# Two key projections and the first value projection ahead of the first out0, and a new written order on every engine, in a four-stage gated layer kernel

## The chip, the cores and the metric

One Trainium2 chip, 8 NeuronCores, the same program on each; the batch of 32 is split four to a core, and the cores don't talk to each other. The metric is the device time in microseconds of the slowest core.

## What is computed

Four residual steps on x (32 x 128 x 1024) with a context of the same shape. Each starts with a layer norm over the last axis:

```python
x = x + tanh(g_xattn[0]) * L0_xattn(layernorm(x), ctx, ctx)   # linear attention: softmax over q's 16 channels, over k's 1024 positions
x = x + tanh(g_ffn[0])   * L0_ffn(layernorm(x))               # 64 experts of rank 8, the top 16 by a router, weighted
x = x + tanh(g_xattn[1]) * L1_xattn(layernorm(x), ctx)        # q, k, v projections, each position attends to a window of 16
x = x + tanh(g_ffn[1])   * L1_ffn(layernorm(x))               # int8-like gate/up/down with row scales and silu
```

## The kernel before

Each core runs four batches, and each batch passes the four steps. A batch is one tile of 128 partitions x 1024 columns (channel by position), or its transpose in 8 chunks. Nothing is scheduled by a program: every engine has a list of calls written by hand, `step(batch)` or `step(batch, group)`, and semaphores between them. A call that waits holds up all that stands behind it on its engine.

The steps that the text speaks of, in the order of a batch (lines of the kernel before):

- *Step one.* DVE takes the maxima of ctx over positions (`max_k`, L1208) and puts them on a diagonal; PE spreads them over the partitions (`spread_max`, L806); DVE subtracts them from the transposed ctx (`shift_k`, L1219), ACT takes the exponential (`exp_k`, L520), and PE multiplies keys and values (`keys_values`, L814, 8 chunks of 128x129). DVE divides by the sum (`scale_kvs`, L1228/1232). Beside it the mean and variance of x are taken (for batches 0 and 1 on DVE, L1180 to 1185; for 2 and 3 on ACT, `sum_x` and `spread(0, ...)`), POOL does the power -1/2, and ACT the exponential of the query (`exp_q`, L526). PE multiplies (`out0`, L826), DVE normalizes (`norm_out0`) and adds the transposed x (`add_x`, on POOL for batches 2 and 3), PE turns the sum back (`turn_x1`, L833).
- *Step two.* `rank_down` (L863, 8 chunks of 2 x 288 columns: 64 router columns and 512 rank columns), DVE's top 16 (`choose_top`, `choose_gate`), `centre_z` and `gate_z` (L1299), PE's `turn_z` (L787), ACT's copy (L600), and `rank_up` (L880, 8 matmuls of 512 columns). The mean of the rows is taken out later with the column sums of the weights: POOL adds 8 chunks (`add_chunks`, L382, when AwT is there), PE sums over partitions (`sum_columns`, L843), ACT copies (`keep_colsum`, L564). The router's keys are folded first (`router_keys`, L795).
- *Step three.* `project_q`, `project_k`, `project_v` and `project_o` (all L782, 2 matmuls of 512 columns), `scores` (L908 for the window's mask, L912: 64 matmuls of 32x32 a group, 4 groups a batch, each cut in FRONT and BACK), DVE's maximum and subtraction (`shift_scores`), ACT's exponential (`exp_scores`), DVE's sum, POOL's product (`weights`), DVE's transpose, `attend` (L933, again 64 of 32x32 a group), and `add_proj`.
- *Step four.* Scaling by rows, rounding, `turn_whole` (L951), `gate_up` (L962), silu, `inner_down` (L971), `result`.

A float32 matmul leaves two records in the trace, so a group of 64 small ones is 128 records, and `project_k` is 4. PSUM holds two halves of four banks: half_b serves step one and two of batch 0 and steps three and four of batches 0 to 2, half_a the rest. SyncE issues the loads in a written order, and a load that waits for a buffer (`after`) holds up the next ones. `project_k(a)` waits for `norm_out0(a)` before, since it writes to banks that out0 fills:

```python
def project_k(a):
    pe.wait_ge(ctx_loaded[a], 16)
    pe.wait_ge(o0_done, a + 1)
    halves(ps_a[a], 2, wk, ctx_in[a % 2][:, :], k_mm)

def project_v(a):
    pe.wait_ge(zT_done, a + 1)
    halves(ps_a[a], 2, wv, ctx_in[a % 2][:, :], v_mm)
```

## Time and profile before

| what | value |
|---|---|
| three runs | 275.46, 266.93, 269.80 us; median 269.8 |
| the profiled execution | 270.59 us |
| its span on the slowest core (core 6) | 268.8 us |
| spans of the other cores | 262.8 to 265.3 us |
| busy: PE, PE weight load | 214.4, 138.7 us |
| busy: DVE, ACT, POOL | 151.3, 110.9, 75.5 us |
| moved by DMA | 21.48 MB, mean 80 GB/s |

A time is that of the slowest core. The profile is of one execution; its span runs from the first to the last instruction of the core. PE is TensorE, DVE VectorE, ACT ScalarE, POOL GpSimd. In a row of the timeline the bracket at the end gives the idle time of the engine just before and what ended it; "issue" there is idle time for which the profile shows no releaser.

### The profile page before, as it was taken

How to read it: one execution, taken by the hardware profiler on the slowest of the kernel's cores; microseconds unless marked ns; L12 is line 12 of the kernel's file. 1: busy time of each engine (PE TensorE's matmuls, PEld its weight loads, DVE VectorE, ACT ScalarE, POOL GpSimd, SP SyncE). 2: the span in 40 equal slices, each digit the busy share in tenths (PEclk: the TensorE clock that was granted, in tenths of full speed). 3: DMA queues.
4: the chain of work that ended last, by engine and by line, in shares of the span. 5: the costliest groups of instructions: out<-in, count | busy, mean ns of one | idle time of the engine just before them, and what ended most of it. 6: DMA issues, size and time to landing. Idle time of an engine off the chain costs nothing.

```text
span 268.8 us, 10341 instructions; the slowest of 8 cores (262.8 to 268.8 us)
## 1 busy us (share of the span) xinstructions
PE 214.4 (80%) x4748; PEld 138.7 (52%) x4748; DVE 151.3 (56%) x292; ACT 110.9 (41%) x166; POOL 75.5 (28%) x104
## 2 busy tenths in 40 slices
PE   0199999899984996789999997799785569647852
PEld 0099577544573575235685864455554464514411
DVE  0673634314445357626689456962479563465995
ACT  1041335225960443278734384358501220536330
POOL 1000991101033050116305425012163040436203
PEclk9999999999997799599999999799976555975999
DMA  7999999992035002900000000000020000000204
GB/s 154 267 271 334 298 271 165 135 151 83 2 98 143 4 4 62 369 5 2 5 6 2 5 2 2 2 0 5 5 80 5 6 5 2 5 0 4 78 0 156
DMA packets 9307, 21.48 MB, mean 80 GB/s; under 512 B 672, under 2 KB 4896, under 8 KB 8624
## 3 DMA queue, kind: packets, MB, share of 16 engines
q1 hardware_dynamic: 8832, 17.68, 21.5%
q0 software_dynamic: 432, 3.15, 7.9%
q8 instruction: 37, 0.61, 1.0%
q14 instruction: 6, 0.05, 0.1%
HBM read 21.87 MB, written 2.10 MB: 89 GB/s over the span
## 4 chain that ended last, share of the span: by engine, by line
PE 67%; DVE 13%; issue 10%; ACT 5%; DMA 3%; POOL 1%; SPq 0%; DVEq 0%; ACTq 0%; POOLq 0%
PE half_a L863 8%; PE half_a L880 8%; PE half_b L782 7%; PE half_a L782 7%; PE half_b L912 5%; PE half_b L933 5%; PE half_b L863 3%; PE half_b L880 3%; PE half_a L912 3%; DMA rows_x<-in_x 3%; PE half_a L814 2%; PE half_b L962 2%; PE half_a L933 2%; PE half_a L826 2%; PE half_b L814 1%
## 5 line engine op out<-in xcount | busy, mean ns | idle before, releaser
L413 POOL TENSOR_TENSOR probs<-probs,p_rs 128x512 f32<-128x512 f32 x12 | 12.5, 1049 | 43.3 <-DVE p_rs L1328 43.3
L933 PE MATMUL half_b<-pT,v_exp 32*32 32x32 f32 x1536 | 19.4, 204 | 5.2 <-issue 3.6
L933 PEld LDWEIGHTS half_b<-pT,v_exp 32*32 32x32 f32 x1536 | 17.3, 115 | 10.5 <-issue 10.2
L912 PE MATMUL half_b<-k_pad,q_exp 32*32 32x32 f32 x1536 | 18.1, 197 | 5.5 <-issue 5.4
L393 POOL TENSOR_SCALAR ve<-ssq 128x1 f32<-128x1 f32 x14 | 2.7, 192 | 69.1 <-ACT passed L545 68.7
L912 PEld LDWEIGHTS half_b<-k_pad,q_exp 32*32 32x32 f32 x1536 | 15.7, 108 | 12.2 <-issue 12.1
L863 PE MATMUL half_a<-agk,norm_own 128*128 128x288 f32 x64 | 17.0, 411 | 0.0
L545 ACT ACTIVATE passed<-rows_x,nm 128x1024 f32<-128x1024 f32 x14 | 16.1, 1148 | 0.4
L880 PE MATMUL half_a<-bw,query_own 128*128 128x512 f32 x32 | 15.4, 626 | 0.0
L782 PE MATMUL half_a<-ctx_in,const 128*128 128x512 f32 x24 | 13.5, 692 | 0.7 <-ACT query_own L600 0.7
L863 PEld LDWEIGHTS half_a<-agk,norm_own 128*128 128x128 f32 x64 | 11.8, 190 | 3.7 <-issue 1.0
L1340 DVE SCALAR_TENSOR_TENSOR o_sb<-half_b,const,o_sb 128x256 f32<-128x256 f32 x12 | 5.5, 468 | 13.4 <-ACT o_sb L626 13.4
L1307 DVE STREAM_TRANSPOSE v_exp<-v_pad 128x1024 f32<-128x1024 f32 x6 | 7.1, 1222 | 8.7 <-ACT v_pad L605 8.7
L912 PE MATMUL half_a<-k_pad,agk 32*32 32x32 f32 x512 | 7.8, 215 | 5.0 <-issue 5.0
L626 ACT ACTIVATE o_sb<-half_b,const 128x256 f32<-128x256 f32 x12 | 5.6, 470 | 14.8 <-PE half_b L933 14.6
L1317 DVE TENSOR_REDUCE n_max<-half_b 128x16 f32<-128x512 f32 x12 | 8.2, 684 | 6.0 <-PE half_b L912 6.0
L446 POOL TENSOR_TENSOR rows_x<-scaled_down,rows_x 128x512 f32<-128x512 f32 x6 | 7.5, 1268 | 11.8 <-DVE scaled_down L1416 11.8
L1334 DVE STREAM_TRANSPOSE pT<-probs 128x512 f32<-128x512 f32 x12 | 8.2, 697 | 4.3 <-POOL probs L413 4.3
L1326 DVE TENSOR_REDUCE p_sum<-probs 128x16 f32<-128x512 f32 x12 | 8.0, 664 | 4.8 <-ACT probs L619 4.6
L912 PEld LDWEIGHTS half_a<-k_pad,agk 32*32 32x32 f32 x512 | 6.7, 126 | 7.7 <-issue 7.7
L806 PE MATMUL half_b<-k_diag,ones 128*128 128x128 f32 x2 | 0.8, 501 | 12.3 <-DVE k_diag L1213 12.3
L540 ACT ACTIVATE nm<-sums 128x1 f32<-128x1 f32 x14 | 2.8, 200 | 18.1 <-DVE rows_x L1345 17.9
(231 smaller groups left out, 495.3 us busy)
## 6 DMA issues: line engine op xcount, KB each, us to landing
row_const<-in_rows SPq DMA_DIRECT2D x1, 2304.0 KB, 11.9
ctx_in<-in_ctx SPq DMA_DIRECT2D x4, 512.0 KB, 4.1
rows_x<-in_x SPq DMA_DIRECT2D x4, 512.0 KB, 15.2
agk<-in_AwT SPq DMA_DIRECT2D x1, 2048.0 KB, 14.5
bw<-in_BwT SPq DMA_DIRECT2D x1, 2048.0 KB, 20.4
out<-rows_x SPq DMA_DIRECT2D x8, 256.0 KB, 2.0
ctxT_own<-in_ctxT SPq DMA_DIRECT2D x3, 512.0 KB, 10.4
norm_own<-in_xT SPq DMA_DIRECT2D x3, 512.0 KB, 6.4
```

Of the source, the lines that this page charges most:

```text
L413: G.tensor_tensor(w, w, scale.unsqueeze(2).broadcast_to([P, TPB, 2 * HD]), ALU.mult).then_inc(w_done, 1)
L446: G.tensor_tensor(rows_x[c][:, half], scaled_down[h][:, half], rows_x[c][:, half], ALU.add).then_inc(out_ready[h], 1)
L545: A.activation(passed[:, :], rows_x[n][:, :], ACT.Square, bias=nm[i][:, n:n + 1], accum_out=ssq[i][:, n:n + 1]).then_inc(sq_done[i], 1)
L782: mm = nc.tensor.matmul(ps[:, bank + n, :], lhsT, rhs[:, n * HALF:(n + 1) * HALF], start=True, stop=True)
L814: mm = nc.tensor.matmul(ps_a[a][:, 3, 0:P + 1], key_buf[a][:, j * P:(j + 1) * P], ctxT_in[a][:, j, :], start=(j == 0), stop=(j == NCH - 1))
L863: mm = nc.tensor.matmul(routed(a, cols), norm_buf[a][:, j * P:(j + 1) * P], agk[:, j, cols], start=(j == 0), stop=(j == NCH - 1))
L880: mm = nc.tensor.matmul(ps_a[a][:, n, :], zT[a][:, j * P:(j + 1) * P], bw[:, j, n * HALF:(n + 1) * HALF], start=False, stop=(j == NZ - 1), ...
L912: mm = nc.tensor.matmul(ps[c, i * 2 * HD:(i + 1) * 2 * HD], q_exp[b][c, t, :], k_pad[b % 2][c, t * HD:(t + 2) * HD], start=False, stop=(i ...
L933: mm = nc.tensor.matmul(ps[c, i * 2 * HD:(i + 1) * 2 * HD], v_exp[b][c, t, :], pT[b][c, t, :], start=True, stop=True)
L1317: V.tensor_reduce(group(n_max[b // 3], g), s_ps, AX.X, ALU.max, negate=True).then_inc(max_done, 1)
L1326: V.tensor_reduce(group(p_sum[b // 3], g), group(probs[b], g), AX.X, ALU.add).then_inc(psum_done, 1)
L1334: V.transpose(group(pT[b], g).rearrange("p a b -> p (a b)"), group(probs[b], g).rearrange("p a b -> p (a b)"))\
```

## The change

Seven things change in the steps themselves: key projections go to banks 1 and 2, the first value projection too, the waits follow from that, `out0` waits for the copied keys, the constants' preparation is cut in two, `centre_z(0)` waits for the column sums, and `sum_x` writes its pass-through in place. The rest is a new order of the calls on every engine.

```diff
+        v_bank = [1, 2, 2, 2]
...
             def copy_k(a):
-                A.activation(k_pad[a % 2][:, PADL:PADL + T], wide(ps_a[a], 2), ACT.Identity, bias=bias[:, 1:2]).then_inc(k_done, 1)
+                A.activation(k_pad[a % 2][:, PADL:PADL + T], wide(ps_a[a], 1), ACT.Identity, bias=bias[:, 1:2]).then_inc(k_done, 1)
...
             def sum_x(a):
-                A.activation(passed[:, :], rows_x[a][:, :], ACT.Copy, accum_out=sums[0][:, a:a + 1]).then_inc(sum_done[0], 1)
+                A.activation(rows_x[a][:, :], rows_x[a][:, :], ACT.Copy, accum_out=sums[0][:, a:a + 1]).then_inc(sum_done[0], 1)
...
             def out0(a):
-                if a == 1:
-                    pe.wait_ge(gk_done, 1)
+                pe.wait_ge(k_done, a + 1)
+                if a == 0:
+                    pe.wait_ge(v_done, 1)
...
             def sum_columns():
-                pe.wait_ge(k_done, 2)
+                pe.wait_ge(o0_done, 2)
...
             def project_k(a):
                 pe.wait_ge(ctx_loaded[a], 16)
-                pe.wait_ge(o0_done, a + 1)
-                halves(ps_a[a], 2, wk, ctx_in[a % 2][:, :], k_mm)
+                if a < 2:
+                    pe.wait_ge(const_in, 16)
+                else:
+                    pe.wait_ge(v_done, a)
+                    pe.wait_ge(sum_done[2], a)
+                if a == 1:
+                    pe.wait_ge(gk_done, 1)
+                halves(ps_a[a], 1, wk, ctx_in[a % 2][:, :], k_mm)
...
             def project_v(a):
-                pe.wait_ge(zT_done, a + 1)
-                halves(ps_a[a], 2, wv, ctx_in[a % 2][:, :], v_mm)
+                if a == 0:
+                    pe.wait_ge(k_done, 1)
+                else:
+                    pe.wait_ge(zT_done, a + 1)
+                halves(ps_a[a], v_bank[a], wv, ctx_in[a % 2][:, :], v_mm)
...
             def prepare():
                 V.tensor_copy(bias[:, 1:3], bias_in[:, 1:3]).then_inc(scaled, 1)
+
+            def prepare_gates():
                 dve.wait_ge(tanh_done, 1)
...
             def centre_z(a):
+                if a == 0:
+                    dve.wait_ge(colsum_in, 1)
```

SyncE's list of loads before is ctx 1, x 0, ctx 0, router, constants, ctxT 0, gates, ctxT 1, x 1, xT 0, AwT, BwT, bf constants, xT 1, x 3, ctxT 2, x 2, ctx 2, ctx 3, ctxT 3, xT 2, xT 3, rows. Now it is constants, ctx 0, router, ctx 1, gates, ctxT 1, ctxT 0, x 0, x 1, xT 0, AwT, xT 1, ctxT 2, ctx 2, BwT, x 2, x 3, bf constants, xT 2, ctxT 3, ctx 3, xT 3, rows. On DVE the constants and router keys come first, then both maxima, both shifts, the statistics of x 0, the gates, one transpose of values and the scaling of kvs 0, the statistics of x 1, the scaling of kvs 1; each `add_x` stands right behind its `norm_out0`. The turns of PE are shown at three places.

PE at the start, before (ctx_in0 and ctx_in1 are the contexts of batches 0 and 1, half_b serves batch 0):

```order
L806 MATMUL half_b<-k_diag0,ones 128x128
L806 MATMUL half_a<-k_diag1,ones 128x128
L795 MATMUL half_a<-probs0 128x64 x8
L814 MATMUL half_b<-ctxT_own,key_own 128x129 x8
L814 MATMUL half_a<-pT0,xs_up0 128x129 x8
L826 MATMUL half_b<-kvs0,query_own 128x136 x8
L826 MATMUL half_a<-kvs1,scaled_down0 128x136 x8
L782 MATMUL half_b<-ctx_in0,const 128x512 x2
L782 MATMUL half_a<-ctx_in1,const 128x512 x2
L833 MATMUL half_b<-const,norm_own 128x128 x8
L863 MATMUL half_b<-agk,norm_own 128x288 x16
```

and now:

```order
L796 MATMUL half_a<-probs0 128x64 x8
L783 MATMUL half_b<-ctx_in0,const 128x512 x2
L783 MATMUL half_a<-ctx_in1,const 128x512 x2
L807 MATMUL half_b<-k_diag0,ones 128x128
L807 MATMUL half_a<-k_diag1,ones 128x128
L783 MATMUL half_b<-ctx_in0,const 128x512 x2
L815 MATMUL half_b<-ctxT_own,key_own 128x129 x8
L815 MATMUL half_a<-pT0,xs_up0 128x129 x8
L828 MATMUL half_b<-kvs0,query_own 128x136 x8
L828 MATMUL half_a<-kvs1,scaled_down0 128x136 x8
L870 MATMUL half_b<-agk,norm_own 128x288 x6
L835 MATMUL half_b<-const,norm_own 128x128 x8
```

The three projections (ctx_in0, ctx_in1, ctx_in0) have come ahead of keys-values, and both turns of x1 stand inside the first rank-down.

ACT around the copy of batch 2's keys (k_pad0), before; probs0 are the scores of batch 0, in four groups:

```order
L605 ACTIVATE v_pad<-half_a,bias 128x1024
L540 ACTIVATE nm2<-sums2 128x1
L545 ACTIVATE passed,ssq2<-rows_x1,nm2 128x1024
L619 ACTIVATE probs0<-probs0 128x512
L526 ACTIVATE query_own<-rows_x2,nb0,rs0 128x1024
L535 ACTIVATE k_pad0<-half_a,bias 128x1024
L619 ACTIVATE probs0<-probs0 128x512 x2
```

and now:

```order
L606 ACTIVATE v_pad<-half_a,bias 128x1024
L521 ACTIVATE key_own<-key_own 128x1024
L620 ACTIVATE probs0<-probs0 128x512 x2
L541 ACTIVATE nm2<-sums2 128x1
L546 ACTIVATE passed,ssq2<-rows_x1,nm2 128x1024
L620 ACTIVATE probs0<-probs0 128x512
L536 ACTIVATE k_pad0<-half_a,bias 128x1024
```

Three exponentials of scores (probs0) stand ahead of the copy now, where one stood.

PE behind the output projection of batch 0 (o_sb0), before; L787 is the turn of z 2, xn2 the input of the query projection of batch 1:

```order
L782 MATMUL half_b<-o_sb0,const 128x512 x2
L782 MATMUL half_b<-xn2,const 128x512 x2
L787 MATMUL half_a<-const,query_own 128x128 x4
L782 MATMUL half_a<-ctx_in0,const 128x512 x2
L880 MATMUL half_a<-bw,query_own 128x512 x4
L908 MATMUL half_b<-const_bf 128x512
```

and now:

```order
L783 MATMUL half_b<-o_sb0,const 128x512 x2
L788 MATMUL half_a<-const,query_own 128x128 x4
L783 MATMUL half_b<-xn2,const 128x512 x2
L887 MATMUL half_a<-bw,query_own 128x512 x2
L783 MATMUL half_a<-ctx_in0,const 128x512 x2
L918 MATMUL half_b<-const_bf 128x512
```

The turn of z stands ahead of the query projection, and the value projection inside the rank-up.

In the last third of PE's list, `gate_up(0, 1)` goes from between batch 3's out0 and its neighbours to behind `project_q(2)`; `inner_down(0, ...)`, `turn_whole(1, 0)`, `turn_whole(1, 1)` and the whole of `attend(2, 0)` now stand behind `project_q(3)`; `turn_whole(1, 2)` and `inner_down(1, ...)` stand behind `project_o(3)`. The order of what follows `turn_whole(2, 0)` on PE is the same. On ACT `norm3(3)` goes ahead of `round_numbers(2, 1)`; on DVE `result(1, ...)` goes behind `add_proj(3)`.

## Rows read from the trace of the kernel before

**Rows 1.** The cores: span in us, mean granted TensorE clock.
```profile
core 0: 263.0 us, clock 0.906
...
core 6: 268.8 us, clock 0.898
```

**Rows 2.** Timeline of the slowest core, 0 to 60 us: start, us, engine, line, output<-input.
```profile
7.99 1.29 DVE L1180 BATCH_NORM_STATS2 st<-rows_x 128x6 f32<-128x512 f32 x2 [7.99 <-DMA rows_x<-in_x]
...
14.44 3.67 PE L795 MATMUL half_a<-probs 16*128 16x64 f32 x16
...
18.04 3.81 PE L814 MATMUL half_b<-ctxT_own,key_own 128*128 128x129 f32 x16
...
24.14 2.02 PE L826 MATMUL half_b<-kvs,query_own 128*128 128x136 f32 x16
...
28.53 9.73 POOL L382 TENSOR_TENSOR colsum<-colsum,agk 128x576 f32<-128x576 f32 x6
...
31.87 1.04 PE L833 MATMUL half_b<-const,norm_own 128*128 128x128 f32 x8
...
32.75 7.93 PE L863 MATMUL half_b<-agk,norm_own 128*128 128x288 f32 x32
...
41.68 0.64 ACT L564 COPY colsum<-half_a 128x576 f32<-128x576 f32 x1 [5.98 <-PE half_a L843]
...
46.75 0.69 DVE L1299 TENSOR_TENSOR query_own<-query_own,gate 128x512 f32<-128x512 f32 x1
...
51.57 4.56 PE L880 MATMUL half_b<-bw,query_own 128*128 128x512 f32 x10 [0.68 <-ACT query_own L600]
```

**Rows 3.** The page's DMA issues: KB each, us from issue to landing.
```profile
agk<-in_AwT SPq DMA_DIRECT2D x1, 2048.0 KB, 14.5
```

**Rows 4.** Timelines of PE and of ACT on the slowest core, 60 to 120 us.
```profile
69.62 1.29 PE L912 MATMUL half_b<-k_pad,q_exp 32*32 32x32 f32 x128
...
71.16 1.88 PE L782 MATMUL half_a<-ctx_in,const 128*128 128x512 f32 x4
...
86.18 0.96 PE L912 MATMUL half_b<-k_pad,q_exp 32*32 32x32 f32 x54 [3.68 <-issue]
87.07 3.78 PE L782 MATMUL half_a<-ctx_in,const 128*128 128x512 f32 x4
...
90.89 1.11 ACT L535 ACTIVATE k_pad<-half_a,bias 128x1024 f32<-128x1024 f32 x1 [12.76 <-PE half_a L782]
...
107.57 2.95 PE L782 MATMUL half_b<-o_sb,const 128*128 128x512 f32 x4 [1.79 <-DVE o_sb L1340]
111.99 3.58 PE L782 MATMUL half_b<-xn,const 128*128 128x512 f32 x4 [1.48 <-DVE rows_x L1345]
...
116.69 1.98 PE L782 MATMUL half_a<-ctx_in,const 128*128 128x512 f32 x4 [0.67 <-ACT query_own L600]
```

**Rows 5.** Timeline of PE, 160 to 180 us.
```profile
169.80 1.07 PE L787 MATMUL half_a<-const,query_own 128*128 128x128 f32 x4 [2.98 <-DVE query_own L1299]
...
171.81 7.86 PE L880 MATMUL half_a<-bw,query_own 128*128 128x512 f32 x16
```

**Rows 6.** Timeline of PE, the query and output projections of batch 3.
```profile
185.35 1.98 PE L782 MATMUL half_a<-xn,const 128*128 128x512 f32 x4 [0.22 <-ACT xn L569]
...
234.57 3.65 PE L782 MATMUL half_a<-norm_own,const 128*128 128x512 f32 x4 [1.09 <-DVE norm_own L1340]
```

**Rows 7.** Timeline of PE, two stops inside 32x32 score matmuls.
```profile
203.99 0.57 PE L912 MATMUL half_a<-k_pad,agk 32*32 32x32 f32 x26 [1.97 <-issue]
...
207.71 1.44 PE L912 MATMUL half_a<-k_pad,agk 32*32 32x32 f32 x90 [1.03 <-issue]
```

**Rows 8.** Groups of PE, 187.3 to 234.6 us: count | busy us, mean ns | idle before, releaser.
```profile
L912 PE MATMUL half_a<-k_pad,agk 32*32 32x32 f32 x512 | 7.8, 215 | 5.0 <-issue 5.0
...
L962 PE MATMUL half_b<-wg,w_cols 128*128 128x512 bf16 x8 | 1.9, 380 | 0.0
```

**Rows 9.** The page's DMA queues: packets, MB, share of 16 engines.
```profile
q8 instruction: 37, 0.61, 1.0%
```

More of the change, by code:

```diff
@@ L604, in copy_v @@
                 need(act, vT_done, 2 * a)
-                A.activation(v_pad[:, PADL:PADL + T], wide(ps_a[a], 2), ACT.Identity, bias=bias[:, 2:3]).then_inc(v_done, 1)
+                A.activation(v_pad[:, PADL:PADL + T], wide(ps_a[a], v_bank[a]), ACT.Identity, bias=bias[:, 2:3]).then_inc(v_done, 1)
             def copy_q(b):
@@ L1024, in _ @@
             scores(0, 0, BACK)
+            scores(0, 1, FRONT)
             spread_max(2)
-            project_v(1)
-            scores(0, 1, FRONT)
             scores(0, 1, BACK)
@@ L1031, in _ @@
             scores(0, 2, BACK)
-            out0(2)
+            project_k(2)
             scores(0, 3, FRONT)
             scores(0, 3, BACK)
-            project_k(2)
+            out0(2)
             attend(0, 0, FRONT)
             attend(0, 0, BACK)
+            attend(0, 1, FRONT)
+            attend(0, 1, BACK)
+            rank_down(2, 0)
             turn_x1(2)
-            rank_down(2, 0)
             rank_down(2, 1)
@@ L1042, in _ @@
             rank_down(2, 3)
-            attend(0, 1, FRONT)
+            attend(0, 2, FRONT)
             rank_down(2, 4)
             rank_down(2, 5)
-            attend(0, 1, BACK)
-            attend(0, 2, FRONT)
             rank_down(2, 6)
@@ L1115, in _ @@
             rank_up(3, 7)
+            scores(2, 1, FRONT)
+            scores(2, 1, BACK)
+            project_v(3)
             scores(2, 2, FRONT)
             scores(2, 2, BACK)
-            project_v(3)
+            turn_whole(0, 2)
+            scores(2, 3, FRONT)
+            project_q(3)
+            attend(2, 0, FRONT)
+            attend(2, 0, BACK)
+            scores(3, 0, FRONT)
+            scores(2, 3, BACK)
+            inner_down(0, 0)
+            inner_down(0, 1)
+            scores(3, 0, BACK)
+            scores(3, 1, FRONT)
+            scores(3, 1, BACK)
+            attend(2, 1, FRONT)
+            scores(3, 2, FRONT)
+            scores(3, 2, BACK)
+            scores(3, 3, FRONT)
+            scores(3, 3, BACK)
             turn_whole(1, 0)
             turn_whole(1, 1)
-            attend(2, 0, FRONT)
-            attend(2, 0, BACK)
-            project_q(3)
-            scores(2, 3, FRONT)
-            gate_up(1, 0)
-            scores(3, 0, FRONT)
-            scores(2, 3, BACK)
-            scores(3, 0, BACK)
-            scores(3, 1, FRONT)
-            gate_up(1, 1)
-            scores(3, 1, BACK)
-            scores(3, 2, FRONT)
-            attend(2, 1, FRONT)
-            scores(3, 2, BACK)
             attend(2, 1, BACK)
-            scores(3, 3, FRONT)
-            scores(3, 3, BACK)
             attend(2, 2, FRONT)
             attend(2, 2, BACK)
+            gate_up(1, 0)
             attend(2, 3, FRONT)
-            turn_whole(1, 2)
             attend(3, 0, FRONT)
@@ L1154, in _ @@
             project_o(3)
+            turn_whole(1, 2)
+            inner_down(1, 0)
+            inner_down(1, 1)
             turn_whole(2, 0)
@@ L1508, in _ @@
-            choose_top(3)
-            choose_gate(3)
-            centre_z(3)
-            gate_z(3)
+            choose_top(3)
+            centre_z(3)
+            choose_gate(3)
+            gate_z(3)
+            up_values(0)
+            silu_product(0)
+            find_scale(0, 2)
+            shift_scores(2, 0)
+            turn_values(2, 1)
+            shift_scores(2, 1)
+            sum_weights(2, 0)
+            shift_scores(2, 2)
+            sum_weights(2, 1)
+            turn_weights(2, 0)
@@ L1523, in _ @@
-            gate_values(1)
-            sum_weights(2, 2)
-            shift_scores(2, 3)
-            sum_weights(2, 3)
-            turn_weights(2, 1)
-            shift_scores(3, 0)
+            keep_odd(2, 0)
+            shift_scores(3, 0)
+            turn_weights(2, 2)
+            shift_scores(3, 1)
+            sum_weights(2, 3)
+            sum_weights(3, 0)
+            turn_weights(2, 3)
+            turn_weights(3, 0)
+            sum_weights(3, 1)
+            shift_scores(3, 2)
+            shift_scores(3, 3)
@@ L1529, in _ @@
+            sum_weights(3, 2)
+            sum_weights(3, 3)
+            keep_odd(2, 1)
+            keep_odd(2, 2)
+            turn_weights(3, 1)
+            turn_weights(3, 2)
+            turn_values(3, 1)
+            gate_values(1)
+            keep_odd(2, 3)
+            keep_odd(3, 0)
+            turn_weights(3, 3)
+            add_proj(2)
             up_values(1)
             silu_product(1)
-            turn_weights(2, 2)
-            turn_weights(2, 3)
-            turn_values(3, 0)
```

311 lines of the change are left out of this document (142 added, 169 removed).

## The prediction

> **What bounds the kernel now.** I read the spans of the cores first, then the page's shares, then the timeline of the slowest core from its start, then the views of PE alone. The slowest core spans 268.8 us where core 0 spans 263.0, at nearly the same granted clock [rows 1]; the profiled execution took 270.6 us, so 1.8 us lie around the span, and it stands 0.8 us above the 269.8 us median. All sums below are made against 270.6. The reader is to see four stretches.
>
> First, a start-up chain that waits for data. DVE sits idle until x of batch 0 lands at 8.0 us; PE does the router keys at 14.4 us, the keys-values product of batch 0 in 3.81 us, where out0 at 24.14 takes 2.02 for as many matmuls of a few more columns, and is never idle for long from then on [rows 2]. 3.81 against 2.02 us says that PE ran at its lower rate (1.2 GHz) until about 22 us. AwT lands at 12.5 + 14.5 = 27.0 us [rows 3], and the seven sums of its chunks on POOL end at 38.26 [rows 2].
>
> Second, 69 to 107 us: PE stops for 3.68 us inside a row of 32x32 score matmuls, runs the key projection of batch 2 in 3.78 us where a full-rate one takes 1.88, and ACT, whose copy of that projection stands ahead of two exponentials, idles 12.76 us for it [rows 4].
>
> Third, 160 to 180 us: PE idles 2.98 us for the gated z of batch 3 and then runs at the lower rate [rows 5].
>
> Fourth, from 187.3 us (end of the query projection of batch 3) to 234.57 (start of the output projection of batch 3): 47.2 us for about 1573 matmul records, 30 ns each, where the 128 records of a score group take 1.29 us when nothing stops them [rows 4, 6]. In this stretch the largest group idles 5.0 us for "issue", with nothing in the profile to wait for. The two stops of 1.97 and 1.03 us at 203.99 and 207.71 lie 126 records and 3.7 us apart; so do the others. The queue of instructions moved 37 packets for the page's 4748 matmuls with as many weight loads, that is one per 128 pairs [rows 7 to 9]. I read it so: a packet of instructions is used up in 1.3 us of small matmuls and takes about 3.7 us to be replaced; large matmuls between them give it time. The Trainium skill (Runtime: NRT & Kernel Launch, Instruction fetch mechanics) agrees on blocks of 256 instructions but says that fetching them is mostly hidden; by that rule the order of small and large matmuls would cost nothing, and the slower rival below would fall away. The stops measured here speak against it.
>
> **The change part by part.** (A) *The front.* PE now does router keys, both key projections, the two spreads, the value projection of batch 0, and only then keys-values. Arrival: 1.0 MB had landed at 8.0 us and 6.1 MB at 27.0, so 0.27 MB/us. Constants, ctx 0 and router are the first 0.98 MB, so PE starts at about 8.0 instead of 14.4. Router keys 3.7 (low rate) end at 11.7; key projection 0 at 3.78 (low rate) ends at 15.4; the rate rises about as long after the start as before (14.4 to 22 there, so 16 here), and projection 1 ends at 17.6. Spreads 0.9 to 18.5, value projection 1.9 to 20.4 (it waits for nothing: its bank and the copy of k are done). Beside it DVE shifts the keys and ACT exponentiates them (18.1 to 20.4), so keys-values run from 20.5 at full rate, about 2.0 each: 22.5 and 24.5; before, the first ended at 21.85 and the second let out0 begin at 24.14.
>
> What is late next is the query side. x of batch 0 is now behind 2.5 MB and lands at 8.0 + 2.05/0.27 = 15.6 us, and its statistics stand behind both key shifts on DVE: statistics from 20.5, POOL's power, bias at 23.0, exponential to 24.4. On DVE the gates, one transpose of values (1.2) and the kvs scaling follow, to 25.7. So the first out0 starts at 25.7 against 24.14 [rows 2]. The second waits for statistics 1, which now stand after that: bias at 28.2, exponential to 29.4, out0 to 31.4, against about 28. Two key projections (1.88 at full rate [rows 4]) no longer follow, so rank-down could start 3.8 earlier; it starts at 31.4 against 32.75. Both transposes of x1 (one was later; 1.04 with the overlap, 0.9 without) now lie inside it: 0.9 + 0.9 + 7.93 ends it at 41.2 against 40.7, and the columns' sum follows. Its copy (0.64) and the routing chain to the gated z took 42.3 to 47.44 [rows 2]; now 43 to 48.2. The first z transpose stands five eighths into rank-down 1 and waits 1.0 us for it. Rank-down 1 ends at 51.7, and rank-up starts there: 51.57 before. From there to the first scores the work is as long as before, with value projection 1 in the place of value projection 0: 69.5 against 69.3. A = +0.2. Bounds: -3.8 (the two projections, if nothing waits) and +3.5 (the exponentials 29.4 later by another chain of statistics, with low rate again).
>
> (B) *69 to 107 us.* Value projection 1 is gone from here: -1.9, at the length of its row. Key projection 2 now stands before the fourth score group and out0, in a stretch where PE hasn't stopped, and ACT has three exponentials of scores ahead of its copy instead of one: the low-rate excess 3.78 - 1.88 = 1.9 goes. B = -3.8. Bounds: 0 (see the first rival) and -6 (the 3.68 us stop goes too in part).
>
> (C) *After the output projection of batch 0.* The query projection of batch 1 waited 1.48 us for the residual add; it ended at 115.57, and then PE did the z transpose and waited for its copy until 116.69 [rows 4]. Now the transpose stands in that wait, since DVE gates z 2 ahead of the add: C = -1.1. Bounds 0 and -1.5.
>
> (D) *z of batch 3.* The first inner-down product (1.9) and 2.98 us of idleness stood there. Now the query projection (1.9) and the second gate/up product (1.9) stand between the end of rank-down 3 and this transpose, and the chain that they cover is 5.1 (42.3 to 47.44 above), leaving a wait of 1.3: -1.7. Rank-up 3 took 7.86 against 6.9 at full rate (16 x 0.43, from 10 in 4.56 at the first [rows 2, 5]); half of that excess goes, since a wait remains: -0.45. D = -2.15. Bounds 0 and -3.
>
> (E) *The stretch of small matmuls.* After query projection 3 now come 1713 records instead of 1573: the first attend of batch 2 (128), both transposes of batch 1's numbers (16), the first inner-down (8), less those of the third number group and second inner-down (12), which move behind output projection 3. 140 x 30 ns = +4.2. What leaves the stretches ahead: the attend 1.3 (as a score group), the transposes 0.5 (16 records at the same 30 ns, a choice on the low side), a gate/up product 1.9 (out of 141 us, the inner-down's place being taken in D) [rows 4, 8]. E = +0.5. Bounds: -3 (a chain on DVE and not the record count set the pace) and +9 (pace and waits as in the slower rival).
>
> (F) *The end.* Output projection 3 ran at the low rate, 3.65 [rows 6]. The last normalization now goes ahead of one rounding on ACT, but gate values 2 on DVE still stand in front of what it feeds, and two results of batch 1 fill a wait there. F = 0; bounds -1.8 (that projection at full rate) and +2 (two transposes, two results and an inner-down late).
>
> The other edits cost nothing: the sum of x written in place has the same elements; BwT lands later (about 38), but rank-up wants it at 51.7; the weights of step four and ctx 2 and 3 keep over 5 us of room, and the rows' load about the distance it had. Their cover is long PE work; without it BwT late is one to one.
>
> Sum: 270.6 + 0.2 - 3.8 - 1.1 - 2.15 + 0.5 + 0 = 264.25, told as 264.2.
>
> **The rivals.** *Given back on DVE.* PE's work gets shorter, DVE's doesn't: PE catches up with it and waits. The first place is attend 1 of batch 0, which now stands ahead of rank-down 2 with nothing between it and attend 0; its weights pass ACT, DVE, POOL and DVE again. Half of B, all of C and the wait in D come back, 1.9 + 1.1 + 1.7 = 4.7: 268.9. For it: where PE's idleness isn't "issue", DVE releases it in most rows [rows 4, 5]. Against: two exponentials that feed this chain no longer stand behind ACT's 12.76 us wait.
>
> *Slower: instructions arrive too late.* From the first scores to attend 1 now come six 32x32 groups (808 records, 6.3 packets) before any rank-down. At 3.7 us a packet they take 23.3 us, not the 18.6 of my walk: +4.7. The last stretch at that pace, 13.4 x 3.7 = 49.5 plus 3.8 of waits on DVE, makes 53.3 instead of 47.2 + 4.2 = 51.4: +1.9. If beside the loads two packets take double (3.5 more each), +7.0: 277.8. It turns the gain into a loss from 6.4 us of added stops on, into more than 2% from 11. For it: the 3.68 us stop fell into such a stretch with loads running. Against: the record total is unchanged, and core 0, with smaller stops, shows that they vary.
>
> *The front pays in full.* Nothing waits for x, and both projections are saved: 264.2 - 0.2 - 3.8 = 260.2. Against: AwT's landing and POOL's sums end at 38.26 whatever PE does. That the change doesn't do what it says is no case here: the order is written out and fixed.
>
> **How the numbers follow.** Forecast 0.45, front in full 0.18, given back 0.26, slower 0.11. A measurement of this kernel can tell about 2%, 5.4 us around 269.8: faster means below 264.4. Just over half of the forecast's mass (0.25), the front (0.18) and a little of given back (0.02) lie below: 0.45. Slower: 0.11. Same: 0.44. The range reaches from a little below the front case to 2 us over 269.8, so that the slower rival and a little more are left out: 257 to 272.
>
> **What would show it.** Right: first out0 later than before (about 25.7), first rank-up at 51.7 within 1 us, first scores near 69.5; output projection 0 at about 107.57 + 0.2 - 3.8 = 104.0; no low-rate key projection 2; the wait before z transpose 3 near 1.3; some 50 us between query projection 3 and output projection 3. Wrong: first scores before 66 or after 72; a stop of over 3 us in the first scores; more "issue" in all than before. If the gain comes whole by 50 us, my account of the front is wrong whatever the time.

## The result and the profile after

The changed kernel took 285.44 us (median of 4 runs, 283.93 to 286.25), the kernel before, run beside it, 272.63 (4 runs, 266.93 to 276.27). The ratio is 1.065, interval [1.050, 1.079]: slower, where 264.2 us and at most 272 were forecast. Medians and counts in this text are over all runs, while a ratio with an interval leaves out a run that was over 1.5% above its kernel's fastest, or in which one half of the chip lagged at a lower clock, so that it isn't the quotient of the medians (1.047 here).

The profiled execution took 285.04 us. Its cores, as in [rows 1], are span and mean granted TensorE clock:

```profile
core 0: 281.9 us, clock 0.770
core 1: 281.9 us, clock 0.770
core 2: 271.1 us, clock 0.855
core 3: 268.1 us, clock 0.856
core 4: 282.2 us, clock 0.818
core 5: 280.2 us, clock 0.829
core 6: 283.2 us, clock 0.816
core 7: 279.9 us, clock 0.819
```

The clocks stand at 0.77 to 0.86, in pairs of neighbours, where [rows 1] has 0.90. The page of the kernel before has these two lines (busy time by engine, granted clock in 40 slices):

```profile
PE 214.4 (80%) x4748; PEld 138.7 (52%) x4748; DVE 151.3 (56%) x292; ACT 110.9 (41%) x166; POOL 75.5 (28%) x104
PEclk9999999999997799599999999799976555975999
```

and the page after:

```profile
PE 233.4 (82%) x4748; PEld 149.2 (53%) x4748; DVE 151.2 (53%) x292; ACT 112.3 (40%) x166; POOL 76.8 (27%) x104
PEclk9999788888886688888888888688995686867997
```

The same 4748 matmuls keep PE busy 19.0 us longer; DVE is busy as long as before. The clock shows an 8 nearly all the way, a level that the line of before doesn't have. Core 6 and core 0 in stretches (busy us and records of PE, PEld, DVE, ACT, POOL, then granted clock, DMA share, GB/s):

```profile
24.00:36.00 12.00, 8.15 (x44) 7.32 (x44) 10.32 (x16) 1.46 (x2) 8.73 (x7) 0.86 1.05 311
36.00:60.00 24.00, 22.70 (x85) 16.31 (x84) 8.48 (x25) 7.88 (x16) 7.02 (x11) 0.82 0.73 157
```

```profile
18.00:24.00 6.00, 5.66 (x35) 4.45 (x33) 5.08 (x14) 4.36 (x4) 0.56 (x1) 0.81 0.97 296
...
28.00:36.00 8.00, 6.84 (x24) 5.99 (x25) 6.54 (x6) 1.11 (x1) 7.69 (x5) 0.55 1.04 297
36.00:60.00 24.00, 23.18 (x87) 17.02 (x86) 7.51 (x25) 7.70 (x16) 6.06 (x11) 0.81 0.70 146
```

The kernel before in the same two stretches, core 6:

```profile
24.00:36.00 12.00, 11.85 (x65) 8.75 (x64) 5.22 (x7) 4.68 (x7) 8.56 (x6) 1.00 1.00 323
36.00:60.00 24.00, 23.32 (x91) 15.59 (x90) 9.28 (x29) 6.73 (x13) 5.83 (x11) 1.00 0.99 168
```

So there is a third level beside 1.00 (2.4 GHz) and 0.50 (1.2 GHz): 0.81. Core 0 is on it from 18 us, with a stretch at 0.50 between; core 6 falls to it at 37 us. PE isn't busier there than before: 8.15 against 11.85 us of 12, and 22.70 against 23.32 of 24. The timeline of PE on core 6 answers to [rows 2, 4 to 6]:

```profile
25.21 2.09 PE L828 MATMUL half_b<-kvs,query_own 128*128 128x136 f32 x16 [1.01 <-ACT query_own L527]
30.14 3.79 PE L828 MATMUL half_a<-kvs,scaled_down 128*128 128x136 f32 x16 [2.84 <-ACT scaled_down L527]
33.76 3.07 PE L870 MATMUL half_b<-agk,norm_own 128*128 128x288 f32 x12
...
39.30 6.08 PE L870 MATMUL half_b<-agk,norm_own 128*128 128x288 f32 x20
...
79.35 1.36 PE L922 MATMUL half_b<-k_pad,q_exp 32*32 32x32 f32 x128
...
118.56 2.39 PE L783 MATMUL half_b<-o_sb,const 128*128 128x512 f32 x4 [1.10 <-DVE o_sb L1354]
...
179.66 10.01 PE L887 MATMUL half_a<-bw,query_own 128*128 128x512 f32 x16
...
196.35 2.15 PE L783 MATMUL half_a<-xn,const 128*128 128x512 f32 x4
...
247.40 3.78 PE L783 MATMUL half_a<-norm_own,const 128*128 128x512 f32 x4 [1.08 <-DVE norm_own L1354]
```

The last 20 records of the first rank-down take 6.08 us; on a core at 1.00 they take 5.02 (core 2 of `after_again`, below). The first scores come at 79.35 us (69.62 before), the output projection of batch 0 at 118.56 (107.57). The Trainium skill (TensorE: Matmul & The Clock Gate, Seeing it yourself) knows this level: a peak-current limiter that takes a whole die to 13/16 = 0.81 when three of its cores run dense matmuls, and that zeroed inputs don't set off. The size agrees; that the whole die goes does not hold throughout: in runs below pairs of cores do, next to pairs at 1.00. The Trainium skill says in the same place that one or two busy cores never set it off; one run in ten on two cores, below, has both at a mean of 0.82, and there the measurement decides.

### The profile page after: what moved, and what is told of

Same layout as the page of the kernel before. It is cut to its first block, busy times and chain, and to the rows that moved or that the text cites. A ratio compares the mean times of both kernels' runs of the same rounds, so it can differ in the third digit from the quotient of the medians.

```text
span 283.2 us, 10339 instructions; the slowest of 8 cores (268.1 to 283.2 us)
## 1 busy us (share of the span) xinstructions
PE 233.4 (82%) x4748; PEld 149.2 (53%) x4748; DVE 151.2 (53%) x292; ACT 112.3 (40%) x166; POOL 76.8 (27%) x104
## 4 chain that ended last, share of the span: by engine, by line
PE 71%; DVE 13%; issue 9%; ACT 3%; DMA 2%; POOL 1%; SPq 0%; DVEq 0%; POOLq 0%; ACTq 0%
PE half_a L870 10%; PE half_a L887 10%; PE half_a L783 7%; PE half_b L783 7%; PE half_b L922 6%; PE half_b L943 5%; PE half_a L828 4%; PE half_b L887 3%; PE half_a L922 3%; PE half_b L972 2%; DMA probs<-in_router 2%; PE half_b L870 2%; PE half_a L815 2%; PE half_a L943 2%; DVE am L1384 2%
## 5 line engine op out<-in xcount | busy, mean ns | idle before, releaser
L943 PE MATMUL half_b<-pT,v_exp 32*32 32x32 f32 x1536 | 18.3, 203 | 4.8 <-issue 3.3
L943 PEld LDWEIGHTS half_b<-pT,v_exp 32*32 32x32 f32 x1536 | 16.4, 116 | 9.0 <-issue 8.8
L870 PE MATMUL half_a<-agk,norm_own 128*128 128x288 f32 x64 | 20.4, 476 | 0.0
L887 PE MATMUL half_a<-bw,query_own 128*128 128x512 f32 x32 | 19.2, 755 | 0.0
L870 PEld LDWEIGHTS half_a<-agk,norm_own 128*128 128x128 f32 x64 | 13.7, 222 | 4.6 <-issue 0.6
L447 POOL TENSOR_TENSOR rows_x<-scaled_down,rows_x 128x512 f32<-128x512 f32 x6 | 8.5, 1429 | 19.7 <-DVE scaled_down L1430 19.7
L1231 DVE TENSOR_TENSOR key_own<-ctxT_own,half_a 128x1024 f32<-128x1024 f32 x2 | 2.4, 1222 | 19.2 <-issue 19.0
L887 PEld LDWEIGHTS half_a<-bw,query_own 128*128 128x128 f32 x32 | 7.3, 236 | 8.9 <-issue 8.7
L870 PE MATMUL half_a<-agk,xs_gate 128*128 128x288 f32 x32 | 9.9, 472 | 0.8 <-ACT colsum L565 0.8
L383 POOL TENSOR_TENSOR colsum<-colsum,agk 128x576 f32<-128x576 f32 x6 | 10.1, 1692 | 0.5
```

Of the source, the lines that this page charges most:

```text
L383: G.tensor_tensor(colsum[:, :], first, agk[:, j, :], ALU.add).then_inc(colsum_done, 1)
L447: G.tensor_tensor(rows_x[c][:, half], scaled_down[h][:, half], rows_x[c][:, half], ALU.add).then_inc(out_ready[h], 1)
L870: mm = nc.tensor.matmul(routed(a, cols), norm_buf[a][:, j * P:(j + 1) * P], agk[:, j, cols], start=(j == 0), stop=(j == NCH - 1))
L887: mm = nc.tensor.matmul(ps_a[a][:, n, :], zT[a][:, j * P:(j + 1) * P], bw[:, j, n * HALF:(n + 1) * HALF], start=False, stop=(j == NZ - 1), ...
L943: mm = nc.tensor.matmul(ps[c, i * 2 * HD:(i + 1) * 2 * HD], v_exp[b][c, t, :], pT[b][c, t, :], start=True, stop=True)
```

## The experiments

Two theories stood at first. *Clock theory*: the new order is fine, and the loss is the clock. *Order theory*: the new order waits longer at any clock. The test: both kernels on two cores (the other six cores' part of the output is left out), and two hybrids. The *front* is all that stands ahead of the first scores. In `front_only` loads and order are the new ones until the first scores and the old ones after; in `rest_only` the other way round.

```diff
-core_ids=list(range(CORES))
+core_ids=list(range(used))     # used = 2: before2, after2
```

> The kernel before on two of the eight cores, with four batches each as in the original; the other batches of the output are not computed. Both theories: the reference for the changed kernel on two cores. The clock theory (the loss lies in a granted clock of 0.81 that eight busy cores bring) expects 255 to 263 us and no stretch at 0.81; the order theory (the loss lies in longer waits of the new order) expects about the same.

> The changed kernel on two cores, four batches each, the rest of the output not computed. Clock theory: no stretch at 0.81, and 4 to 8 us faster than the kernel before on two cores, as the prediction's sum had it (6.4 us). Order theory: 8 us or more slower than it even at full clock.

> The new front (loads, both key projections and value projection 0 ahead of out0, both turns of x1 inside rank-down 0) up to the first scores, then the old order. Clock theory, if the front is what brings the lower clock: 0.81 from 30 to 50 us on as in the changed kernel, 280 us or more. If the front is not what brings it: within 3 us of the kernel before. Order theory: the loss splits over both parts, each 5 to 9 us slower.

> The old front up to the first scores, then the new order. Clock theory, if the front brings the lower clock: full clock until the first scores, and 5 to 8 us faster than before. If the rest brings it: 0.81 from some point behind 70 us, 275 us or more. Order theory: 5 to 9 us slower than before.

Measured: `before2` 268.75 us (4 runs). `after2` 267.66 (10 runs, ratio to the eight-core kernel before 0.985, [0.979, 0.991]); nine of them at clocks of 0.90 to 0.93, and one at 283.24 us with both cores at 0.82. `front_only` 276.82 (274.88 to 284.04), with a pair at 0.81 to 0.84 in three of four runs. `rest_only` 268.19 (10 runs, 0.993 [0.989, 0.998]), no core below 0.90. The order theory falls: on two cores the changed kernel is 1.1 us below the kernel before by the medians, within the spread of `before2` (264.2 to 270.3), not 8 us slower. `front_only` took 274.88 us in its run without a low pair, but that is one late core (273.1 us, the other seven 260.3 to 264.2). The clock theory holds for where the time goes, and the low level comes with the front; its "eight cores are needed" falls with the one run of `after2`, and its gain of 4 to 8 us was about 1.

From here I count: a pair (0 and 1, 2 and 3, ...) is low where one of its cores has a mean granted clock of 0.85 or less. A late fall slips through this rule: cores 2 and 3 of the profile above, which fall at 138 us, have means of 0.855 and 0.856. Over all experiments the kernel before had 15 low pairs of 284; the changed kernel had 10 of 16 in its four runs above, and 4 of 20 on the chip of the second series.

**What in the front?** Second series, against the kernel before on the same chip (7 of 76 pairs low, 271.82 us). `early_x` moves the loads of x 0 and x 1 up and their statistics on VectorE ahead of `shift_k`, `zero_rank` fills AwT and BwT with zeros, `before_dip` delays the second out0 in the kernel before.

```diff
 early_x, SyncE:
+            load_x(0)
             load_ctx(1)
+            load_x(1)
 zero_rank:
-            load(aw, AwT[:, :, :], aw_in)
-            load(bw[:, :, :], BwT[:, :, :], bw_in)
+                G.memset(aw, 0.0).then_inc(aw_in, 16)
+                G.memset(bw[:, :, :], 0.0).then_inc(bw_in, 16)
 before_dip, ScalarE:
             exp_k(1)
+            for n in range(6):
+                A.activation(passed[:, :], rows_x[0][:, :], ACT.Copy).then_inc(late, 1)
             exp_q(1)
```

> The changed kernel as it is, beside the three others on one chip. Both theories: most runs at 280 to 287 us with at least one pair of cores at a mean granted clock of 0.81 to 0.85; on a run where no core falls to 0.81, about 267 us, as the two-core runs of it gave.

> The changed kernel with x of batches 0 and 1 loaded behind the first context and their statistics on VectorE ahead of the shifted keys, so that the second out0 product no longer waits 2.84 us at 27 to 30 us. Dip theory (the stretch at half clock at 29 to 33 us, and the return from it into the first rank product, is what brings 0.81): no stretch at 0.50 before 60 us, no core at 0.81, 264 to 267 us. Density theory (the products themselves, begun earlier and with fewer gaps, draw the lower clock, dip or not): 0.81 on at least one pair of cores in most runs, 278 to 288 us, as the changed kernel.

> The changed kernel with the operands of the rank-down and rank-up products (AwT and BwT) set to zero by GpSimd in place of their loads: the same instructions, other data; the results of these products and what follows from them are left out. Density theory in its electrical form (what the products switch decides): fewer or no cores at 0.81 between 34 and 68 us; a core that falls at 18 to 20 us, ahead of these products, may still fall; time 264 to 272 us. Dip theory (the pattern of busy and idle decides, whatever the data): unchanged, one or more pairs at 0.81 from 37 us on, 278 to 288 us.

> The kernel before with six copies of 1024 columns on ScalarE (some 6.6 us) ahead of the exponentials of the second query, so that its second out0 product waits 4 to 5 us at 26 us and a stretch at half clock follows; all else as before. Dip theory: 0.50 at 28 to 33 us and then 0.81 on one or more pairs of cores in most runs, 285 to 292 us. Density theory: 0.50 perhaps, no 0.81 after it, 274 to 279 us (the delay of 4 to 6 us alone).

Measured: `after_again` 281.61 us, 4 of 20 pairs low (runs without one: 267.93 and 271.88). `early_x` 281.37, 12 of 20, though the second out0 doesn't wait and core 6 shows no stretch at 0.50. `zero_rank` 270.69, none of 40. `before_dip` 271.75, 4 of 44, and its profile shows no stretch at 0.50 either, so the delay didn't make the dip it was meant to (its second out0 waits 0.20 us). The dip theory, as the only cause, falls with `early_x`; and in `after_again` cores 0, 1, 2 and 7 dip to 0.50 at 28 to 36 us and come back to 1.00. `early_x`, core 6:

```profile
20.00:26.00 6.00, 4.87 (x41) 4.71 (x42) 3.95 (x12) 5.34 (x5) 0.00 (x0) 1.00 1.00 318
26.00:32.00 6.00, 4.09 (x31) 3.69 (x30) 4.79 (x5) 0.00 (x0) 5.03 (x3) 1.00 1.10 327
32.00:38.00 6.00, 6.00 (x34) 4.97 (x33) 3.97 (x4) 3.05 (x6) 5.69 (x5) 0.93 0.97 292
38.00:44.00 6.00, 5.18 (x18) 3.58 (x17) 0.40 (x1) 2.37 (x6) 4.51 (x10) 0.81 0.72 201
```

The fall comes at 36 us, inside the first rank-down, on six cores at once. Third series (before on this chip: 2 of 52, 268.65 us), variations on `early_x`:

```diff
 early_x_turns, TensorE (before_turns is the reverse, in the kernel before):
+            turn_x1(0)
             rank_down(0, 0)
...
             sum_columns()
+            turn_x1(1)
 early_x_zero_kv:
-                halves(ps_a[a], 1, wk, ctx_in[a % 2][:, :], k_mm)
+                halves(ps_a[a], 1, wk if a > 1 else zeros[:, :], ctx_in[a % 2][:, :], k_mm)
 early_x_zero_aw:
-            load(aw, AwT[:, :, :], aw_in)
+                G.memset(aw, 0.0).then_inc(aw_in, 16)
```

> The kernel of early_x (x loaded early; 281 us, 11 of 20 pairs of cores at 0.81 to 0.83 in its five runs) with the two turns of x1 on TensorE where they stood before: the first ahead of the first rank product and the second behind the column sums, so that the 32 records of rank-down run in a row. If the group of both turns between pieces of the first rank product (33.8 to 35.6 us, where all six cores fell) is what sets off the lower clock: few pairs at 0.81, 264 to 268 us. If the order of these calls does not matter, only the unbroken stretch of products of real data from 21 to 41 us: pairs at 0.81 in most runs, 278 to 284 us.

> The kernel of early_x with a tile of zeros as the weights of the three early projections (keys of batches 0 and 1, first values), whose results it leaves out: the same instructions at the same times. If the early projections' own switching brings the lower clock: no core at 0.81 at 34 to 36 us, 264 to 268 us. If the rank product decides and the projections only made the stretch before it denser in time: unchanged, pairs at 0.81 in most runs, 278 to 284 us.

> The kernel of early_x with AwT alone set to zero by GpSimd in place of its load (the rank-down products' moving operand; their results are left out), BwT as loaded. If the rank-down product of real data at 31 to 41 us sets the lower clock off: no core at 0.81 there. If the lower clock needs that start, 264 to 270 us; if any later dense stretch sets it off as well (rank-up at 52 to 68 us, or from 138 us, where two cores of the changed kernel fell), 274 to 284 us with the fall at those times.

> The kernel before with both turns of x1 placed between pieces of the first rank product, as the changed kernel has them, and nothing else changed. If that group sets off the lower clock: pairs of cores at 0.81 to 0.84 in over half of the runs, median 276 to 284 us. If not: as the kernel before, 268 to 273 us, with a pair at 0.82 to 0.85 in about one run of four, as in the runs of before on the last chip.

(By the rule above it is 12 of 20 for `early_x`, not 11.) Measured: `early_x_turns` 285.36 us, 18 of 20. `early_x_zero_kv` 279.06, 17 of 24: neither the place of the turns nor the data of the early projections is needed for the fall. `before_turns` 276.69, 3 of 20, in three of its five runs (the kernel before: in 2 of 13). The median lies in the range that was named for "the turns set it off"; whether they add to the odds is left open by five runs. `early_x_zero_aw` 267.95, 1 of 40 (0.994 [0.989, 1.000]); its core 6:

```profile
20.00:26.00 6.00, 3.84 (x32) 3.65 (x32) 6.00 (x8) 5.17 (x5) 5.68 (x5) 1.00 0.21 65
32.00:38.00 6.00, 5.89 (x33) 5.00 (x34) 4.39 (x6) 1.80 (x3) 0.00 (x0) 1.00 0.88 275
38.00:44.00 6.00, 5.18 (x23) 3.76 (x22) 0.34 (x1) 3.62 (x9) 3.58 (x9) 1.00 0.17 54
```

PE is as busy as in `early_x` (5.89 and 5.18 us against 6.00 and 5.18) and stays at 1.00. But the DMA share tells on the experiment: 0.21 at 20 to 26 us, where `early_x` has 1.00. Zeroing the operand took 2 MB of loads away as well, and the two aren't told apart; the same holds for `zero_rank`.

Fourth series (before: 2 of 52, 269.93 us). Does the product ahead of the rank-down matter, or the loads behind AwT?

```diff
 early_x_fill, TensorE, ahead of rank_down(0, 0) (range(2) in early_x_fill2):
+                for _ in range(4):
+                    for n in range(2):
+                        nc.tensor.matmul(ps_a[0][:, 2 + n, :], wk, ctx_in[1][:, n * HALF:(n + 1) * HALF], ...)
 before_gap, VectorE:
+            for n in range(4):
+                V.tensor_reduce(scratch[:, n:n + 1], rows_x[1][:, :], AX.X, ALU.max)
             add_x(0)
```

> The kernel of early_x with eight further products of one key projection's shape (128x512, wk by the second context, into a bank that the first rank product overwrites) between the second out0 product and the first rank product, where TensorE waited 1.9 to 2.5 us and where the kernel before has its two key projections. Theory of the start from idle (the first rank product of real data, begun out of a wait of 2 us or more, brings the lower clock; the kernel before begins it out of key projections): at most one pair in ten at 0.81, 265 to 270 us. Theory of the load (the sum of real products is what counts): more pairs than the 12 of 20 of early_x, 281 to 288 us.

> The kernel of early_x_turns (18 of 20 pairs at 0.81 to 0.84, 285.4 us) with the loads behind AwT in the order of the kernel before (BwT first, the second x of columns fifth), so that x1 of the second batch comes later and VectorE and the queues do other things during the first rank product. If the new order of loads brings the lower clock: few pairs, 265 to 272 us. If the stretch of TensorE ahead of the rank product does (theory of the start from idle, or of the load): 15 or more of 20 pairs, 282 to 288 us.

> The kernel before with four reductions of 1024 columns on VectorE (4.8 us) ahead of the first sum of x1, so that TensorE waits about 3.9 us between its key projections and the first rank product. Theory of the start from idle: 0.81 from 36 to 40 us on, on one or more pairs of cores in most runs, 280 to 290 us. Theory of the load or of the loads: as the kernel before plus the wait, 272 to 275 us, with low pairs in one run of four.

Measured: `early_x_fill` 269.02 us, 2 of 40 (0.997 [0.990, 1.003]). `early_x_turns_loads` 284.15, 13 of 16: the loads behind AwT aren't it. `before_gap` 273.11, 0 of 16: neither is a start from idle. There PE waits 4.50 us ahead of the first turn of x1, core 6 shows the dip that `before_dip` missed (0.50 at 36 to 38 us), and no 0.81 follows. PE in `early_x_fill`, core 6, and its clock there:

```profile
29.92 7.13 PE L836 MATMUL half_b<-ctx_in,const 128*128 128x512 f32 x16
36.89 3.07 PE L876 MATMUL half_b<-agk,norm_own 128*128 128x288 f32 x12
```

```profile
26.00:36.00 10.00, 9.94 (x48) 6.43 (x47) 8.33 (x9) 0.00 (x0) 9.53 (x7) 1.00 0.97 298
36.00:44.00 8.00, 8.00 (x42) 6.28 (x41) 1.12 (x2) 3.09 (x6) 0.97 (x1) 1.00 0.48 174
```

PE is busy 17.94 of 18 us on real data and keeps 1.00: a busier PE is not what brings the fall. The two kernels of this series that stayed up began the rank-down at about 37 us (36.89, and 37.37 in `before_gap`), after GpSimd's sums. That alone can't be it: the kernel before begins it at 32.75 with the sums running to 38.26, and is seldom low. Fifth series (before: 4 of 28, 272.23 us):

```diff
 early_x_hold, ahead of rank_down(0, 0):
+                        pe.wait_ge(colsum_done, NCH - 1)
 early_x_no_sums:
+                n = NR if j == 1 else 8
-                G.tensor_tensor(colsum[:, :], first, agk[:, j, :], ALU.add)
+                G.tensor_tensor(colsum[:, :n], first[:, :n], agk[:, j, :n], ALU.add)
```

> The kernel of early_x_fill (269.0 us, 2 of 40 pairs low) with four of its eight further products: they take 3.8 us in place of 7.1, so that the first rank product begins at about 32.5 us, as in the kernel before, and 4 to 5 us of GpSimd's column sums of AwT lie beside it. If it is the projections directly ahead that keep full clock: at most one pair in ten at 0.81, 264 to 268 us. If it is the later start of the rank product (36.7 us there), behind GpSimd's sums: 8 or more of 20 pairs, 278 to 285 us.

> The kernel of early_x with its first rank product held until GpSimd has made the column sums of AwT (36 to 38 us), with no products in the wait of 6 to 8 us. If the overlap of these sums with the rank product, or the early start of the rank product, brings the lower clock: at most one pair in ten low, 270 to 274 us (early_x at full clock, about 265, and the 6 to 8 us). If projections ahead of it are needed: most runs with low pairs, 284 to 292 us.

> The kernel of early_x with GpSimd's seven sums over AwT cut from 576 to 8 columns but for the first (the column sums are left out), so that hardly any lie beside the first rank product, which begins as early as in early_x. If the overlap with GpSimd's sums brings the lower clock: few pairs low, 263 to 267 us. If the rank product's early start does, sums or not: 10 or more of 20 pairs low, 278 to 284 us.

Measured: `early_x_fill2` 281.61 us, 6 of 16. `early_x_hold` 287.33, 5 of 20. `early_x_no_sums` 280.35, 9 of 16, with cores 2 to 5 falling at 25 us, in out0, ahead of the rank-down. Its core 4:

```profile
24.67 2.31 PE L829 MATMUL half_b<-kvs,query_own 128*128 128x136 f32 x16
```

```profile
24.00:28.00 4.00, 3.95 (x31) 3.78 (x30) 2.00 (x7) 1.11 (x1) 2.62 (x7) 0.89 0.82 252
28.00:36.00 8.00, 7.06 (x38) 5.90 (x38) 6.39 (x7) 0.93 (x2) 0.00 (x0) 0.81 1.02 291
```

The overlap with GpSimd falls as a cause. Four products ahead don't do what eight did (6 of 16 against 2 of 40). `early_x_hold` changed two things: it makes PE wait 7.19 us, and core 6 then runs at 0.50 from 34 to about 41 us. So its 5 of 20 doesn't tell what a late start alone does. A caution on all of these: the series ran on different chips, and `early_x` itself on one of them only. Where its own count is missing, its neighbours of the same series stand for it (`early_x_turns` 18 of 20, `early_x_turns_loads` 13 of 16, `early_x_no_sums` 9 of 16); 2 of 40 and 1 of 40 are far from these, 5 or 6 of 16 to 20 are not. None of my single causes holds alone.

## Why the prediction was wrong

**The step that failed** is a silent one: every duration was taken from a trace in which the clock was 1.00 or 0.50, and the term for a new level, set off by the new front, was missing from the sum and from the rivals. It is worth 10 to 18 us between runs (`after2`: 283.24 against a median of 267.5 for its other nine; `after_again`: 281.6 to 285.7 against 267.9 and 271.9), and 17.8 us between cores: the 8 low cores of `after_again` span 281.2 us on the mean, the other 32 of its five runs 263.4. The rival "instructions arrive too late" had the right sign, but not the cause.

**The steps at full clock.** A second step failed too, B. The 32 cores' 263.4 us stand against 264.3 for the 138 cores in pairs that weren't low of the kernel before on that chip: 0.9 us gained where the sum has 6.35. In `after_again` core 2 kept full clock and spans 264.0 us; its rows, and then two of core 3, whose clock never dips at 28 to 36 us:

```profile
38.67 5.02 PE L870 MATMUL half_b<-agk,norm_own 128*128 128x288 f32 x20
...
71.67 1.29 PE L922 MATMUL half_b<-k_pad,q_exp 32*32 32x32 f32 x128
...
79.77 1.98 PE L783 MATMUL half_a<-ctx_in,const 128*128 128x512 f32 x4
...
85.13 0.56 PE L922 MATMUL half_b<-k_pad,q_exp 32*32 32x32 f32 x42 [2.29 <-issue]
87.05 3.96 PE L828 MATMUL half_a<-kvs,query_own 128*128 128x136 f32 x16 [1.36 <-ACT k_pad L536]
...
108.61 1.98 PE L783 MATMUL half_b<-o_sb,const 128*128 128x512 f32 x4 [1.09 <-DVE o_sb L1354]
110.68 0.66 PE L788 MATMUL half_a<-const,query_own 128*128 128x128 f32 x4
112.07 1.96 PE L783 MATMUL half_b<-xn,const 128*128 128x512 f32 x4 [0.73 <-DVE rows_x L1359]
113.86 1.88 PE L887 MATMUL half_a<-bw,query_own 128*128 128x512 f32 x4
...
159.57 0.66 PE L788 MATMUL half_a<-const,query_own 128*128 128x128 f32 x4 [0.51 <-DVE query_own L1313]
...
163.32 7.13 PE L887 MATMUL half_a<-bw,query_own 128*128 128x512 f32 x16
...
177.13 1.95 PE L783 MATMUL half_a<-xn,const 128*128 128x512 f32 x4 [0.40 <-ACT v_pad L606]
...
228.28 3.78 PE L783 MATMUL half_a<-norm_own,const 128*128 128x512 f32 x4 [1.08 <-DVE norm_own L1354]
```

```profile
29.08 2.12 PE L828 MATMUL half_a<-kvs,scaled_down 128*128 128x136 f32 x16 [2.84 <-ACT scaled_down L527]
...
69.58 1.29 PE L922 MATMUL half_b<-k_pad,q_exp 32*32 32x32 f32 x128
```

Set beside core 6 of before [rows 2, 4 to 6], core 2 flatters the change: core 6 is the slowest of its run (268.8 us, the others 262.8 to 265.3), and core 2 is in the middle of its own (full-clock cores 257.3 to 268.0). So the table has that pair of cores and, beside it, the mean of the six full-clock cores of this profile of `after_again` less the mean of all eight of the profile before. The parts run from the start of one product to the start of the next: first scores, output projection 0, query projection 1, query projection 3, output projection 3, end. What E takes out of the stretches ahead, 3.7 us, is counted in D.

| part | forecast | core 2 less core 6 | mean less mean |
|---|---|---|---|
| A, to the first scores | +0.2 | +2.05 | +2.3 |
| B, to output projection 0 | -3.8 | -1.0 | +2.1 |
| C, to query projection 1 | -1.1 | -0.96 | -0.8 |
| D, to query projection 3 | -5.85 | -8.3 | -6.4 |
| E, to output projection 3 | +4.2 | +1.9 | +1.9 |
| F, to the end | 0 | +1.5 | +0.6 |
| sum | -6.35 | -4.8 | -0.3 |

- *A, the front.* The account was right in kind, the second query is late and rank-down waits for it: in the profile of the changed kernel out0 began at 25.21 (25.7 forecast), the second at 30.14 after a wait of 2.84 us. It was short by what the wait does to the clock: that out0 ran at 0.50, in 3.79 us instead of 2.0. Core 3 has the same wait without the dip and comes to its first scores at 69.58, as forecast.
- *B, 69 to 107 us.* The forecast priced what the slowest core showed. Its key projection 2 at the low rate, 3.78 us, was at full rate, 1.98 or 1.99 us, on cores 1, 3 and 5 of the same run. In the changed kernel that projection did run in 1.98 us. But out0 now waits 1.36 us for the copied keys, on all six cores, a wait that the diff adds and that I hadn't priced, and PE waits 0.4 to 1.3 us for attend's weights. The low rate only moved on, to out0 (3.96 us on core 2) or to the turn of x and the rank-down behind it. The instruction stop of 3.68 us shrank to 2.29 on core 2, but all "issue" in the stretch is about what it was (4.0 to 4.7 us, 2.5 to 5.4 before). These don't add up to the whole 5.9 us between forecast and mean; the rest is open.
- *C, after output projection 0.* The size is luck. From the end of the output projection to the query projection it is 1.5 us as before; the -0.96 is the output projection itself at full rate (1.98 us, 2.95 before). What was forecast, no stop between query projection 1 and the next product, came true (rank-up follows at once at 113.86, where the turn of z and a wait took 1.1 us), but it lies in the interval of D.
- *D, to query projection 3.* On core 2 against core 6, C's 1.1 us and the query projection at full rate (1.96, 3.58 before, not forecast) are in it. There the wait for the gated z is 0.51 (2.98 before, 1.3 forecast), and rank-up 7.13 (7.86 before, 7.4 forecast). C and D together: -6.95 forecast, -7.2 by the means.
- *E, the last stretch.* On eight cores the 140 further records cost less than 30 ns each; the two profiles on two cores differ by 3.8 us here, so this isn't settled.

The medians on two cores say the same, 267.66 against 268.75. So even at full clock the forecast of 264.2 us would have been low by some 3 us.

**The rivals.** "The front pays in full" is out: the front cost 2 us. "Given back on DVE" is right in part, since B came back and more, but mostly through ACT's copy and the clock. Of the signs named for a wrong account, first scores after 72 us came true (79.35, at 0.81 from 37 us); of those for a right one, output projection 0 near 104.0 didn't (118.56, and 108.61 on core 2 at full clock).

**What stays open.** Shown: the time goes into the level 0.81; it comes with the new front (`front_only` 3 of 16 pairs, in three of four runs, `rest_only` 0 of 40, before 0 of 76 on that chip), though whether the front alone makes it as frequent as the whole change isn't shown; with zeros for AwT and without its load it all but vanishes (1 of 80). Refuted as single causes: the dip to 0.50, the place of the turns, the data of the early projections, the order of the loads behind AwT, a start from idle, the overlap with GpSimd's sums, a busier PE. Not settled: which property of the front raises the odds, and whether AwT's data or its load is the part that counts. A kernel with the load of AwT kept and its product run on zeros would tell, and wasn't tried.

**A version without the loss** is `rest_only`: the old loads and front with the new order behind the first scores, 0.993 [0.989, 0.998] of the time before in ten runs, and no low pair. The 0.7% is less than the 2% that the prediction called measurable.

## What to carry to other kernels

Read the granted clock of every core before any stretch is timed, and count how many cores are at each level over several runs: a change that saves a few microseconds of waits can move the odds of a level that costs 10 to 18. The clock column has a blind spot at the start: key projections 0 and 1 of `after_again`, core 2, take 3.78 and 1.92 us, and it reads 1.00 for both. When parts of two kernels are timed against each other, take the mean over cores: one core each gave -4.8 us here where the means give -0.3. When an order is changed in two places, build both halves: here one gains 0.7% and the other brings the low level. When a wait is removed ahead of one product, look at what the next product then waits for; the wait and its low rate tend to move on by one.

## What the runs showed of the hardware

- A third level of TensorE's clock, 0.81, that pairs of neighbouring cores take together and then keep, but for stretches at 0.50, for a hundred microseconds or more.
- It comes by chance: the changed kernel had one to four of four pairs low on one chip, and none to two on another. Two busy cores are enough (1 run of 10, both at a mean of 0.82). Before it falls, PE need not be busier than in a kernel that stays up: 17.94 of 18 us busy at 1.00 in `early_x_fill`.
- It was seen to fall in four places: at 18 us in the early projections, at 25 in out0, at 34 to 38 in the first rank-down, and at 138 us on cores 2 and 3 of the changed kernel.
